# A new order for VectorE's unit, mask and maximum in one pass, and two of four mixes copied by ScalarE

## The chip, the cores and the metric

The kernel runs on one core of a Trainium2 chip. A core has TensorE (PE, matrix products into the PSUM banks), VectorE (DVE), ScalarE (ACT), GpSimd (POOL) and SyncE (SP, which issues DMAs). Each engine runs its own instructions in order and waits on semaphores for the others. The metric is the device time of one execution in microseconds, lower is better.

## What is computed

The reference is a small audio tower on 32 sequences: a depthwise convolution, then four pairs of attention-like and feed-forward-like layers on 64 features. The change is in the last layer, product-key attention with 8 heads and 64 x 64 keys:

```python
sim = jnp.einsum('pbnhd,pkhd->pbnhk', q, pk_keys)          # 2 halves x 64 scores
scores, idx = jax.lax.top_k(sim, 16)                       # best 16 of each half
score = scores[0][..., :, None] + scores[1][..., None, :]  # sums of the two halves
final_scores, pk_idx = jax.lax.top_k(score, 16)            # best 16 sums
final_scores = jax.nn.softmax(final_scores, axis=-1)
k = jnp.einsum('bnhk,bnhkd->bnhd', kv_scores, keys_table[ind])     # same for v
attn = softmax(where(causal, q @ k.T, -max))               # per head, 128 tokens
out  = (attn @ v) @ Wo
```

## The kernel before, in words

The first stage, to about 1727 us, holds all the other layers; the diff does not touch it. The last stage keeps the tokens in 8 groups of 4 sequences (512 tokens, 128 partitions). A unit is one head for one group, so there are 64 units, run as four iterations of a hardware loop over a block of 16 units (`some_units`, L2082). Each block ends when all engines have ended.

In a unit, three of the four sequences take the sum over all 4096 keys as dense products. They are cut into 32 chunks, two per pair, 16 pairs: `p` = 0 to 15. For each pair PE makes the sums of the two half scores with selector matrices (`pe_sum`, L1629, of fp16 values), ScalarE takes the exponential (`act_exp`, L1719), VectorE sets those under the threshold to zero (`dve_weights`, L1763), and PE multiplies by the table's chunk (`pe_product`, L1643), two pairs behind. Two pairs of PSUM banks alternate, so the sums of pair p wait for the weights of pair p - 2.

The fourth sequence takes its 16 rows by gather. VectorE finds their numbers (`dve_chosen_rows`, L1851) and their weights (`dve_row_weights`, L1865). GpSimd issues 16 indirect DMAs (`pool_gather`, L1871), ScalarE scales the rows in the next unit (`act_scale_rows`, L1884, two rows after the exponential of each of eight pairs), GpSimd adds the 16 scaled rows (`pool_sum_rows`, L1894), and PE adds their turned sum into the bank of the products (`pe_turn_row_sum`, L1919).

While unit u runs its pairs, each engine also does the steps before the pairs for unit u + 1 (and scores for u + 2) and the attention for unit u's predecessor, written by hand into the p slots of `some_units`. That order is what the diff changes. GpSimd's program is, per unit: `pool_sum_rows` (it waits for the scaled rows of this unit, and for the second count of `rows_chosen`, which `dve_row_weights` gives), `pool_front` (input and weights of a later unit, L1743), `pool_gather`.

```python
                lay.pool_sum_rows(pool, u)
                if u + 1 < UNITS:
                    lay.pool_front(pool, u + 2, (j * UNITS + u + 3) % groups)
                lay.pool_gather(pool, u, other)
```

The four mixes (`split16`) are the parts of the two half scores, high and low, in the four combinations; the first two come from `dve_split` (L1944), the other two are copies of halves of these (`dve_mixes`, L1957). `dve_masked` (L1979) adds the causal mask to the attention scores in PSUM and writes `msk`, and `dve_attention_max` (L1985) takes the maximum of each row. `link` (L1757) makes VectorE wait for an instruction of its own.

Of the kernel before, what the change touches and what calls it, by code (L numbers as in the profile page):

```python
# [33 lines left out]
GS = 4  # L34
# [1514 lines left out]
class Memory3:  # L1549
# [23 lines left out]
             "probs_turned", "probs_copied", "out", "out_added", "dve", "output_weights", "rows_chosen", "rows_summed",  # L1573
             "rows_sum_turned", "rows_added", "rows_scaled") + tuple(f"row_{r}_gathered" for r in range(TOPK))

# [275 lines left out]
    def dve_chosen_rows(self, v, k, part):  # L1851
        m, s = self.m, self.s
        if part == 0:
            self.link(v, v.tensor_copy(m.places32[:], m.places[:]))
            self.link(v, v.tensor_tensor(m.chosen[:], spread(m.order[:], 1, TOPK), spread(m.places32[:], 2, CANDIDATES),
                                         ALU.is_equal))
        else:
            self.link(v, v.tensor_tensor(m.chosen[:], m.chosen[:], spread(m.row_numbers[:], 1, TOPK), ALU.mult))
            if m.backs:

                v.wait_ge(s["rows_scaled"], TOPK * k)
            self.link(v, v.tensor_reduce(m.rows32[:], m.chosen[:], AX.X, ALU.add))
            v.tensor_copy(m.rows[:], m.rows32[:]).then_inc(s["rows_chosen"], 1)
# [80 lines left out]
    def dve_split(self, v, k, q):  # L1944

        m, s = self.m, self.s
        if k > 1:
            v.wait_ge(s["mixes_in_psum"], 2 * (k - 1))
        by_part = m.split16[:].rearrange("p x b (s i k) -> p x (b s) i k", s=2, i=2)[:, :, 0:2 * DENSE]
        scores = m.sc[:, q, :].rearrange("p (c x k) -> p x c k", x=2, k=PART)[:, :, 0:2 * DENSE]  # L1950
        self.link(v, v.tensor_scalar(by_part[:, 0:2, :, 0, :], scores, SCORE_MIN, None, ALU.max))
        for x in range(2):
            last = v.scalar_tensor_tensor(by_part[:, x, :, 1, :], scores[:, x], SCORE_MIN, by_part[:, x, :, 0, :], ALU.max,
                                          ALU.subtract)
        self.link(v, last)

    def dve_mixes(self, v):  # L1957
        m, s = self.m, self.s
        dense = slice(0, DENSE)
        v.tensor_copy(m.split16[:, 2:4, dense, 0:KEYS], m.split16[:, 0:2, dense, 0:KEYS])  # L1960
        v.tensor_copy(m.split16[:, 2, dense, KEYS:2 * KEYS], m.split16[:, 1, dense, KEYS:2 * KEYS])
        v.tensor_copy(m.split16[:, 3, dense, KEYS:2 * KEYS], m.split16[:, 0, dense, KEYS:2 * KEYS]).then_inc(s["scores_split"], 1)

# [14 lines left out]

    def dve_masked(self, v, k):  # L1979
        m, s = self.m, self.s  # L1980
        v.wait_ge(s["kv_turned"], k)
        v.tensor_tensor(m.msk[:].rearrange("p (b t) -> p b t", b=GS), m.ps[:, 7, :].rearrange("p (b t) -> p b t", b=GS),  # L1982
                        spread(m.w["causal"], 1, GS), ALU.add).then_inc(s["masked"], 1)

    def dve_attention_max(self, v, k):  # L1985
        m, s = self.m, self.s
        v.wait_ge(s["masked"], k)
        self.link(v, v.tensor_reduce(m.amax[:], m.msk[:].rearrange("p (b t) -> p b t", b=GS), AX.X, ALU.max))  # L1988
        v.tensor_scalar(m.amax[:], m.amax[:], -F ** -0.5, None, ALU.mult).then_inc(s["attn_max"], 1)  # L1989
# [13 lines left out]
def first_front(nc, m, lay):  # L2003
# [4 lines left out]
    with nc.Block() as block:  # L2008
# [26 lines left out]
        def _(a):  # L2035
            lay.act_queries(a, 1, 0)
            lay.act_scores(a, 1, 0)
            lay.act_exp16(a, 1)
            lay.act_mixes(a, 1, 0, 0)
            lay.act_factor(a, 1, 0)  # L2040
# [5 lines left out]
        def _(v):  # L2046
# [16 lines left out]
            for second in range(2):  # L2063
                lay.dve_places(v, second)
            for part in range(2):
                lay.dve_chosen_rows(v, 1, part)
# [3 lines left out]
            lay.dve_split(v, 1, 0)  # L2070
            lay.dve_mixes(v)
            lay.dve_factor(v, 1)
# [9 lines left out]
def some_units(nc, m, lay, j):  # L2082
# [6 lines left out]
    with nc.Block() as block:  # L2089
# [21 lines left out]
        def _(pe):  # L2111
            for u in range(UNITS):
                k, other = u + 1, (u + 1) % 2
                for p in range(PAIRS):
                    for c in (2 * p, 2 * p + 1):
                        lay.pe_sum(pe, u, c)
                    for c in (2 * p - LAG, 2 * p + 1 - LAG):
                        if c >= 0:
# [15 lines left out]
                    if p == 14:  # L2134
                        lay.pe_spread_factor(pe, k)
                    if p == 14:
                        lay.pe_turn_row_sum(pe, u)
            for c in range(CHUNKS - LAG, CHUNKS):
# [5 lines left out]
        def _(a):  # L2144
            for u in range(UNITS):
                k, other = u + 1, (u + 1) % 2
                for p in range(PAIRS):
                    lay.act_exp(a, u, p)
                    if p < TOPK // 2:
                        lay.act_scale_rows(a, u, 2 * p)  # L2150
                    if p == 4:
# [7 lines left out]
                    if p in (7, 8):  # L2159
                        lay.act_attention(a, k, p - 7)  # L2160
                    if p == 11:
                        lay.act_probs(a, k)
# [17 lines left out]
        def _(v):  # L2180
            for u in range(UNITS):
                k, other = u + 1, (u + 1) % 2
                for p in range(PAIRS):
                    lay.dve_weights(v, u, p)
                    if p == 0:
                        lay.dve_candidates(v)
                    if p == 1:
                        lay.dve_best16(v, 0)
                        lay.dve_row_numbers(v, (u + 1) % GROUPS == 0)
                    if p == 2:  # L2190
                        lay.dve_kv(v, k, other)
                    if p == 3:
# [6 lines left out]
                    if p == 5:  # L2199
                        lay.dve_masked(v, k)  # L2200
                        lay.dve_less_largest(v, other)
                    if p == 6:
                        lay.dve_attention_max(v, k)
                        lay.dve_less_threshold(v, other)
                        lay.dve_chosen_rows(v, k, 0)
                    if p == 7:
                        lay.dve_split(v, k, other)
                    if p == 8:
                        lay.dve_chosen_rows(v, k, 1)
                        lay.dve_mixes(v)  # L2210
                        lay.dve_factor(v, k)
                        lay.dve_row_weights(v, k)
                    if p in (9, 10):
                        lay.dve_first8(v, k, u % 2, p - 9)
                    if p == 12:
                        lay.dve_key_numbers(v, u % 2, 0)
                    if p in (11, 12):
                        lay.dve_strike8(v, u % 2, p - 11)
                    if p == 13:
                        lay.dve_out(v, k, (j * UNITS + (u + groups - 1)) % groups)  # L2220
                    if p in (14, 15):
                        lay.dve_second8(v, p - 14)
                    if p == 15:
                        lay.dve_key_numbers(v, u % 2, 1)


def last_back(nc, m, lay):
# [3 lines left out]
    with nc.Block() as block:  # L2231
# [17 lines left out]
        @block.vector  # L2249
        def _(v):  # L2250
            lay.dve_kv(v, 1, 1)
            lay.dve_masked(v, 1)
            lay.dve_attention_max(v, 1)
            lay.dve_out(v, 1, lay.groups - 1)
# [197 lines left out]
```

## Time and profile before

| | us |
|---|---|
| median of 3 runs | 4241.4 (4241.04 to 4243.45) |
| profiled execution, whole time | 4239.36 |
| its span, first to last instruction | 4237.6 |
| PE busy | 3598.5 (85%) |
| VectorE busy | 3240.3 (76%) |
| ScalarE busy | 2207.6 (52%) |
| GpSimd busy | 1418.1 (33%) |
| mean granted clock of PE | 0.907 |

The shares are over both stages. GpSimd is idle in the first stage, so its share in the last stage is much higher. A timeline row gives the start, the duration, the engine, the line, the operation, what it writes and reads, and in brackets the idle time ahead of it with what ended it. Engines overlap the end of one instruction with the start of the next, so the distance of two starts is the cost, not the duration.

### The profile page before, as it was taken

How to read it: one execution, taken by the hardware profiler on the slowest of the kernel's cores; microseconds unless marked ns; L12 is line 12 of the kernel's file. 1: busy time of each engine (PE TensorE's matmuls, PEld its weight loads, DVE VectorE, ACT ScalarE, POOL GpSimd, SP SyncE). 2: the span in 40 equal slices, each digit the busy share in tenths (PEclk: the TensorE clock that was granted, in tenths of full speed). 3: DMA queues.
4: the chain of work that ended last, by engine and by line, in shares of the span. 5: the costliest groups of instructions: out<-in, count | busy, mean ns of one | idle time of the engine just before them, and what ended most of it. 6: DMA issues, size and time to landing. Idle time of an engine off the chain costs nothing. (4 is left out here: it accounts for less than half of the span.)

```text
span 4237.6 us, 58175 instructions
## 1 busy us (share of the span) xinstructions
PE 3598.5 (85%) x17882; PEld 2210.5 (52%) x17882; DVE 3240.3 (76%) x10431; ACT 2207.6 (52%) x4733; POOL 1418.1 (33%) x1565
## 2 busy tenths in 40 slices
PE   3688979797979898599898798899799888798896
PEld 2455555555555555355555455555455555455554
DVE  5475756666666766588988789888788898789886
ACT  3334343434343342366666566666566666666664
POOL 0000000000000000266555455556456556465654
PEclk9888879797979899699999899999899999999998
DMA  4000000000000000111111111111011111111112
GB/s 121 7 1 8 1 7 1 7 1 7 1 8 1 8 1 7 38 55 32 33 51 32 30 52 32 34 55 34 25 55 34 53 33 34 50 34 32 54 32 39
DMA packets 56666, 120.35 MB, mean 28 GB/s; under 512 B 27520, under 2 KB 35968, under 8 KB 53888
## 3 DMA queue, kind: packets, MB, share of 16 engines
q0 software_dynamic: 33280, 68.22, 6.4%
q1 hardware_dynamic: 22896, 46.15, 3.6%
q8 instruction: 162, 2.65, 0.3%
q14 instruction: 184, 1.51, 0.1%
q10 hardware_dynamic: 144, 1.82, 0.1%
HBM read 115.06 MB, written 1.05 MB: 27 GB/s over the span
## 5 line engine op out<-in xcount | busy, mean ns | idle before, releaser
L1652 PE MATMUL ps<-wts,table 128*128 128x384 f32 x4096 | 1542.7, 501 | 0.0
L1726 ACT ACTIVATE exps<-ps,shift 128x768 f32<-128x768 f32 x1024 | 920.7, 900 | 816.6 <-PE ps L1638 751.0
L1770 DVE SCALAR_TENSOR_TENSOR wts<-ps,exps 128x768 f32<-128x768 f32 x1024 | 979.0, 956 | 278.3 <-ACT exps L1726 67.1
L1881 POOL DMA_INDIRECT gathered<-table_rows_dram,rows x1040 | 991.8, 954 | 333.7 <-issue 319.8
L1652 PEld LDWEIGHTS ps<-wts,table 128*128 128x128 f32 x4096 | 775.3, 196 | 358.2 <-issue 32.1
L1638 PE MATMUL ps<-mixes,sel 128*128 128x384 f16 x2048 | 522.1, 338 | 223.9 <-DVE wts L1770 148.4
L2423 POOL IOTA order<- 128x54 int32 x1 | 0.2, 168 | 1727.4 <-PEq L2407 1727.4
L1906 POOL TENSOR_TENSOR gathered<-gathered 128x1024 f32<-128x1024 f32 (+2 forms) x192 | 278.7, 1452 | 686.2 <-DVE row_weights L1869 676.2
L1090 PE MATMUL ps<-path,tree_w 128*128 128x512 f16 x2040 | 485.6, 389 | 1.6 <-ACT path L1216 1.1
L1638 PEld LDWEIGHTS ps<-mixes,sel 128*128 128x128 f16 x2048 | 169.9, 102 | 494.9 <-DVE wts L1770 294.1
L1892 ACT ACTIVATE gathered<-gathered,row_weights 128x128 f32<-128x128 f32 x1024 | 362.5, 394 | 69.6 <-DMA gathered<-table_rows_dram,rows 68.0
L1090 PEld LDWEIGHTS ps<-path,tree_w 128*128 128x128 f16 x2040 | 200.5, 101 | 238.8 <-issue 21.6
L1269 DVE TENSOR_TENSOR path<-path,turn 128x2048 f16<-128x2048 f16 x224 | 268.2, 1222 | 43.5 <-PE ps L1090 38.4
L618 DVE TENSOR_TENSOR room<-room,ps 128x512 f32<-128x512 f32 x96 | 65.9, 687 | 138.4 <-PE ps L507 138.4
L1664 PE MATMUL ps<-wo,kvT 64*128 64x64 f32 x520 | 72.5, 280 | 88.0 <-DVE kvT L1977 88.0
L845 ACT ACTIVATE room<-ps,l2max 128x128 f32<-128x128 f32 x256 | 90.4, 370 | 103.2 <-DVE l2max L885 103.2
L1664 PEld LDWEIGHTS ps<-wo,kvT 64*128 64x128 f32 x520 | 63.5, 189 | 127.8 <-DVE kvT L1977 126.0
L512 PE MATMUL ps<-packed,room 128*128 128x64 f32 x768 | 128.9, 327 | 0.0
L512 PEld LDWEIGHTS ps<-packed,room 128*128 128x128 f32 x768 | 116.7, 235 | 21.8 <-issue 21.8
L1228 ACT ACTIVATE product<-ps 128x512 f32<-128x512 f32 x64 | 37.4, 597 | 153.2 <-PE ps L1090 153.1
L568 ACT ACTIVATE room<-ps,packed 128x512 f32<-128x512 f32 x96 | 65.9, 687 | 92.5 <-PE ps L500 92.4
L1614 PEld LDWEIGHTS ps<-ident,split 128*128 128x128 f16 x780 | 68.1, 116 | 81.1 <-issue 51.8
(301 smaller groups left out, 5622.4 us busy)
## 6 DMA issues: line engine op xcount, KB each, us to landing
table<-table_dram SPq DMA_DIRECT2D x9, 2048.0 KB
gathered<-table_rows_dram,rows POOLq DMA_INDIRECT x1040, 2.5
front<-head_dram SPq DMA_DIRECT2D x66, 128.0 KB, 2.1
path<-tree_w_dram SPq DMA_DIRECT2D x16, 512.0 KB, 8.6
room<-win_dram SPq DMA_DIRECT2D x9, 640.0 KB, 3.8
path<-wide_dram SPq DMA_DIRECT2D x1, 1920.0 KB, 12.3
packed<-pack_dram ACTq DMA_DIRECT2D x1, 1774.0 KB, 12.5
wo<-head_dram SPq DMA_DIRECT2D x64, 16.0 KB
```

What stands on the lines that cost most here:

```text
L512: last = pe.matmul(m.ps[:, 2, b * F:(b + 1) * F], act[:, u, b * T:(b + 1) * T], w2[:, u * F:(u + 1) * F], start=False, stop=u == units - 1 ...
L845: a.activation(pr[:, r, b, k, :], m.ps[:, score_bank(i), c * T:(c + 1) * T], ACT.Exp, bias=m.l2max[:, pair, 4 * r + c:4 * r + c + 1], scal ...
L1090: return pe.matmul(m.ps[:, bank[d], :], m.tree_w[:, place, :], m.path[:, path, :], start=first, stop=last)
L1269: ins = v.tensor_tensor(m.path[:, slots(kind, level, at), :], m.path[:, parents, :], spread(m.turn[:, level[-1], :], 1, n), ALU.mult)
L1638: ins = pe.matmul(m.ps[:, c % 4, 0:NDENSE], m.sel[:, e * 128:(e + 1) * 128], m.mixes[:, u % 2, c // SELECTORS, :], start=True, stop=True)
L1652: pe.matmul(m.ps[:, 4 + u % 2, 0:NDENSE], m.table[:, table, c * 128:(c + 1) * 128], m.wts[:, (u * CHUNKS + c) % RING, :], start=c == 0, st ...
L1664: pe.matmul(m.ps[:, 6, b * F:(b + 1) * F], m.kvT[0:F, at], m.wo[:, other, :], start=True, stop=True)
L1726: a.activation(m.exps[:, at, :], m.ps[:, at, 0:NDENSE], ACT.Exp, bias=m.shift[:, 0:1]).then_inc(s["exp"], 1)
L1770: v.scalar_tensor_tensor(m.wts[:, at, :], m.ps[:, sums, 0:NDENSE], 0.0, m.exps[:, sums, :], ALU.is_ge, ALU.mult).then_inc(s["weights"], 1)
L1881: pool.indirect_dma_start(m.gathered[:, place, r, :], None, m.dram["table_rows"], bass.IndirectOffsetOnAxis(m.rows[:, r:r + 1], 0)).then_i ...
L1892: a.activation(row, row, ACT.Copy, scale=m.row_weights[:, r:r + 1]).then_inc(s["rows_scaled"], 1)
L1906: pool.tensor_tensor(first, first, second, ALU.add).then_inc(s["rows_added"], 1)
```

## The change

- VectorE: the mask is added and the maximum taken by four `tensor_tensor_reduce` (one per sequence) in place of one addition and one reduction. `dve_mixes` goes. The steps of a unit stand in other slots: `kv` at p = 1 (was 2), the three parts of `chosen_rows` at p = 9, 10, 11 (were two, at 6 and 8), factor at 8, `row_weights` at 11 (was 8), maxima at 12 (were 9 and 10), strikes at 14 and 15 (were 11 and 12), key numbers at p = 0 of the next unit (were 12 and 15).
- ScalarE: the two other mixes are three copies at p = 9 (`act_more_mixes`). Rows are scaled at p = 1 to 8 (were 0 to 7).
- PE: the turned row sum of a unit is taken at p = 1 of the next (was p = 14 of its own).
- GpSimd and SyncE: nothing.

```diff
@@ -1854,8 +1854,9 @@
             self.link(v, v.tensor_copy(m.places32[:], m.places[:]))
             self.link(v, v.tensor_tensor(m.chosen[:], spread(m.order[:], 1, TOPK), spread(m.places32[:], 2, CANDIDATES),
                                          ALU.is_equal))
+        elif part == 1:
+            self.link(v, v.tensor_tensor(m.chosen[:], m.chosen[:], spread(m.row_numbers[:], 1, TOPK), ALU.mult))
         else:
-            self.link(v, v.tensor_tensor(m.chosen[:], m.chosen[:], spread(m.row_numbers[:], 1, TOPK), ALU.mult))
             if m.backs:
 
                 v.wait_ge(s["rows_scaled"], TOPK * k)
@@ -1952,14 +1953,17 @@
         for x in range(2):
             last = v.scalar_tensor_tensor(by_part[:, x, :, 1, :], scores[:, x], SCORE_MIN, by_part[:, x, :, 0, :], ALU.max,
                                           ALU.subtract)
-        self.link(v, last)
-
-    def dve_mixes(self, v):
-        m, s = self.m, self.s
+        last.then_inc(s["two_mixes_split"], 1)
+
+    def act_more_mixes(self, a, k):
+        m, s = self.m, self.s
+        a.wait_ge(s["two_mixes_split"], k)
+        if k > 1:
+            a.wait_ge(s["mixes_in_psum"], 2 * (k - 1))
         dense = slice(0, DENSE)
-        v.tensor_copy(m.split16[:, 2:4, dense, 0:KEYS], m.split16[:, 0:2, dense, 0:KEYS])
-        v.tensor_copy(m.split16[:, 2, dense, KEYS:2 * KEYS], m.split16[:, 1, dense, KEYS:2 * KEYS])
-        v.tensor_copy(m.split16[:, 3, dense, KEYS:2 * KEYS], m.split16[:, 0, dense, KEYS:2 * KEYS]).then_inc(s["scores_split"], 1)
+        a.copy(m.split16[:, 2:4, dense, 0:KEYS], m.split16[:, 0:2, dense, 0:KEYS])
+        a.copy(m.split16[:, 2, dense, KEYS:2 * KEYS], m.split16[:, 1, dense, KEYS:2 * KEYS])
+        a.copy(m.split16[:, 3, dense, KEYS:2 * KEYS], m.split16[:, 0, dense, KEYS:2 * KEYS]).then_inc(s["scores_split"], 1)
 
     def dve_factor(self, v, k):
 
@@ -1977,15 +1981,14 @@
         v.tensor_tensor(m.kvT[:], m.ps[:, 4 + q, :], m.factorT[:, q, :], ALU.mult).then_inc(s["kv"], 1)
 
     def dve_masked(self, v, k):
+
         m, s = self.m, self.s
         v.wait_ge(s["kv_turned"], k)
-        v.tensor_tensor(m.msk[:].rearrange("p (b t) -> p b t", b=GS), m.ps[:, 7, :].rearrange("p (b t) -> p b t", b=GS),
-                        spread(m.w["causal"], 1, GS), ALU.add).then_inc(s["masked"], 1)
-
-    def dve_attention_max(self, v, k):
-        m, s = self.m, self.s
-        v.wait_ge(s["masked"], k)
-        self.link(v, v.tensor_reduce(m.amax[:], m.msk[:].rearrange("p (b t) -> p b t", b=GS), AX.X, ALU.max))
+        for b in range(GS):
+            at = slice(b * T, (b + 1) * T)
+            last = v.tensor_tensor_reduce(m.msk[:, at], m.ps[:, 7, at], m.w["causal"], 1.0, LOWEST, ALU.add, ALU.max,
+                                          m.amax[:, b:b + 1])
+        self.link(v, last)
         v.tensor_scalar(m.amax[:], m.amax[:], -F ** -0.5, None, ALU.mult).then_inc(s["attn_max"], 1)
 
     def dve_out(self, v, k, group):
@@ -2036,6 +2039,7 @@
             lay.act_queries(a, 1, 0)
             lay.act_scores(a, 1, 0)
             lay.act_exp16(a, 1)
+            lay.act_more_mixes(a, 1)
             lay.act_mixes(a, 1, 0, 0)
             lay.act_factor(a, 1, 0)
             lay.act_mixes(a, 1, 0, 1)
@@ -2062,13 +2066,12 @@
                 lay.dve_best16(v, part)
             for second in range(2):
                 lay.dve_places(v, second)
-            for part in range(2):
+            for part in range(3):
                 lay.dve_chosen_rows(v, 1, part)
             lay.dve_floor(v, 1)
             lay.dve_less_largest(v, 0)
             lay.dve_less_threshold(v, 0)
             lay.dve_split(v, 1, 0)
-            lay.dve_mixes(v)
             lay.dve_factor(v, 1)
             lay.dve_row_weights(v, 1)
             for half in range(2):
@@ -2114,6 +2117,8 @@
                 for p in range(PAIRS):
                     for c in (2 * p, 2 * p + 1):
                         lay.pe_sum(pe, u, c)
+                    if u and p == 1:
+                        lay.pe_turn_row_sum(pe, u - 1)
                     for c in (2 * p - LAG, 2 * p + 1 - LAG):
                         if c >= 0:
                             lay.pe_product(pe, u, c)
@@ -2133,8 +2138,7 @@
                         lay.pe_out(pe, k)
                     if p == 14:
                         lay.pe_spread_factor(pe, k)
-                    if p == 14:
-                        lay.pe_turn_row_sum(pe, u)
+            lay.pe_turn_row_sum(pe, UNITS - 1)
             for c in range(CHUNKS - LAG, CHUNKS):
                 lay.pe_product(pe, UNITS - 1, c)
 
@@ -2146,8 +2150,8 @@
                 k, other = u + 1, (u + 1) % 2
                 for p in range(PAIRS):
                     lay.act_exp(a, u, p)
-                    if p < TOPK // 2:
-                        lay.act_scale_rows(a, u, 2 * p)
+                    if 0 < p <= TOPK // 2:
+                        lay.act_scale_rows(a, u, 2 * p - 2)
                     if p == 4:
                         lay.act_values(a, k)
                     if p == 5:
@@ -2158,6 +2162,8 @@
                         lay.act_scores(a, k, u % 2)
                     if p in (7, 8):
                         lay.act_attention(a, k, p - 7)
+                    if p == 9:
+                        lay.act_more_mixes(a, k)
                     if p == 11:
                         lay.act_probs(a, k)
                     if p in (12, 14):
@@ -2183,12 +2189,15 @@
                 for p in range(PAIRS):
                     lay.dve_weights(v, u, p)
                     if p == 0:
+                        if u:
+                            for second in range(2):
+                                lay.dve_key_numbers(v, other, second)
                         lay.dve_candidates(v)
                     if p == 1:
+                        lay.dve_kv(v, k, other)
                         lay.dve_best16(v, 0)
+                    if p == 2:
                         lay.dve_row_numbers(v, (u + 1) % GROUPS == 0)
-                    if p == 2:
-                        lay.dve_kv(v, k, other)
                     if p == 3:
                         lay.dve_best16(v, 1)
                         lay.dve_places(v, 0)
@@ -2198,30 +2207,30 @@
                         lay.dve_places(v, 1)
                     if p == 5:
                         lay.dve_masked(v, k)
+                    if p == 6:
                         lay.dve_less_largest(v, other)
-                    if p == 6:
-                        lay.dve_attention_max(v, k)
                         lay.dve_less_threshold(v, other)
-                        lay.dve_chosen_rows(v, k, 0)
                     if p == 7:
                         lay.dve_split(v, k, other)
                     if p == 8:
+                        lay.dve_factor(v, k)
+                    if p == 9:
+                        lay.dve_chosen_rows(v, k, 0)
+                    if p == 10:
                         lay.dve_chosen_rows(v, k, 1)
-                        lay.dve_mixes(v)
-                        lay.dve_factor(v, k)
+                    if p == 11:
+                        lay.dve_chosen_rows(v, k, 2)
                         lay.dve_row_weights(v, k)
-                    if p in (9, 10):
-                        lay.dve_first8(v, k, u % 2, p - 9)
                     if p == 12:
-                        lay.dve_key_numbers(v, u % 2, 0)
-                    if p in (11, 12):
-                        lay.dve_strike8(v, u % 2, p - 11)
+                        lay.dve_first8(v, k, u % 2, 0)
+                        lay.dve_first8(v, k, u % 2, 1)
                     if p == 13:
                         lay.dve_out(v, k, (j * UNITS + (u + groups - 1)) % groups)
                     if p in (14, 15):
+                        lay.dve_strike8(v, u % 2, p - 14)
                         lay.dve_second8(v, p - 14)
-                    if p == 15:
-                        lay.dve_key_numbers(v, u % 2, 1)
+            for second in range(2):
+                lay.dve_key_numbers(v, (UNITS - 1) % 2, second)
 
 
 def last_back(nc, m, lay):
@@ -2250,7 +2259,6 @@
         def _(v):
             lay.dve_kv(v, 1, 1)
             lay.dve_masked(v, 1)
-            lay.dve_attention_max(v, 1)
             lay.dve_out(v, 1, lay.groups - 1)
 
 
```

## Rows read from the trace of the kernel before

**Rows 1.** Busy time in stretches: PE, PEld, DVE, ACT, POOL, then granted clock, DMA, GB/s

```profile
2400.00:3000.00 600.00, 531.38 (x2445) 321.80 (x2442) 521.52 (x1819) 380.98 (x772) 347.68 (x380) 0.96 0.14 40
2449.80:2453.20 3.40, 1.41 (x9) 0.86 (x8) 3.26 (x15) 0.09 (x2) 1.37 (x1) 0.99 0.00 0
2453.20:2456.60 3.40, 3.40 (x13) 1.98 (x12) 3.09 (x14) 1.31 (x2) 3.17 (x4) 0.51 0.00 0
```

**Rows 2.** Waits, whole run: engine, line, releaser, us in all, times, longest

```profile
POOL gathered L1906 <- DVE row_weights L1869: 676.2, 64, 23.8
...
ACT gathered L1892 <- DMA gathered<-table_rows_dram,rows: 68.0, 102, 1.8
```

**Rows 3.** Timeline of GpSimd, one unit's additions and gathers

```profile
2416.13 4.51 POOL L1906 TENSOR_TENSOR gathered<-gathered 128x1024 f32<-128x1024 f32 x3 [23.61 <-DVE row_weights L1869]
...
2420.72 0.46 POOL L1910 TENSOR_TENSOR row_sum<-gathered 128x128 f32<-128x128 f32 x1
...
2423.26 1.04 POOL L1881 DMA_INDIRECT gathered<-table_rows_dram,rows  x1 [0.15 <-issue]
...
2442.30 0.95 POOL L1881 DMA_INDIRECT gathered<-table_rows_dram,rows  x1 [0.31 <-issue]
```

**Rows 4.** Timeline of ScalarE, parts of p = 7 and 8 in two units

```profile
2410.04 0.58 ACT L1695 COPY sc<-ps 128x512 f32<-128x512 f32 x1
...
2410.51 0.41 ACT L1734 ACTIVATE probs<-msk,amax 128x128 f32<-128x128 f32 x1
...
2444.89 0.40 ACT L1892 ACTIVATE gathered<-gathered,row_weights 128x128 f32<-128x128 f32 x1 [0.46 <-DMA gathered<-table_rows_dram,rows]
...
2445.97 0.88 ACT L1726 ACTIVATE exps<-ps,shift 128x768 f32<-128x768 f32 x1
```

**Rows 5.** Timeline of VectorE, p = 6 to 8, and the next unit's row_weights

```profile
2408.44 0.17 DVE L1854 CAST places<-places 128x16 f32<-128x16 uint32 x1
...
2408.65 1.06 DVE L1855 TENSOR_TENSOR chosen<-order,places 128x864 f32<-128x864 f32 x1
...
2411.66 0.96 DVE L1770 SCALAR_TENSOR_TENSOR wts<-ps,exps 128x768 f32<-128x768 f32 x1
...
2412.54 1.05 DVE L1858 TENSOR_TENSOR chosen<-chosen,row_numbers 128x864 f32<-128x864 f32 x1
...
2413.62 1.05 DVE L1862 TENSOR_REDUCE rows<-chosen 128x16 f32<-128x864 f32 x1
...
2414.71 0.17 DVE L1863 CAST rows<-rows 128x16 int32<-128x16 f32 x1
...
2414.79 0.25 DVE L1960 COPY split<-split 128x384 f16<-128x384 f16 x1
...
2415.22 0.20 DVE L1968 TENSOR_REDUCE sum<-e 128x4 f32<-128x64 f32 x1
...
2415.75 0.23 DVE L1869 TENSOR_SCALAR row_weights<-e,sum 128x16 f32<-128x16 f32 x1
...
2451.46 0.23 DVE L1869 TENSOR_SCALAR row_weights<-e,sum 128x16 f32<-128x16 f32 x1
```

**Rows 6.** Groups of instructions by shape: count, busy us, mean ns, idle before

```profile
L1982 DVE TENSOR_TENSOR msk<-ps,packed 128x512 f32<-128x512 f32 x65 | 44.2, 680 | 2.2 <-PE ps L1665 2.2
...
L1996 DVE TENSOR_TENSOR outw<-ps,arec 128x256 f32<-128x256 f32 x65 | 27.6, 424 | 5.9 <-PE ps L1681 3.7
...
L1734 ACT ACTIVATION_READ_ACCUMULATOR probs<-msk,amax 128x1 f32 x260 | 49.7, 191 | 0.0
```

**Rows 7.** Timeline, both ends of the stage and one iteration's end

```profile
1777.47 0.96 DVE L1770 SCALAR_TENSOR_TENSOR wts<-ps,exps 128x768 f32<-128x768 f32 x1 [8.42 <-ACT exps L1726]
...
2359.24 4.51 POOL L1906 TENSOR_TENSOR gathered<-gathered 128x1024 f32<-128x1024 f32 x3 [10.36 <-DVE row_weights L1869]
...
2392.91 0.96 DVE L1770 SCALAR_TENSOR_TENSOR wts<-ps,exps 128x768 f32<-128x768 f32 x1 [18.85 <-ACT exps L1726]
...
4188.44 4.52 POOL L1906 TENSOR_TENSOR gathered<-gathered 128x1024 f32<-128x1024 f32 x3 [8.89 <-DVE row_weights L1869]
```

More of the change, by code:

```diff
@@ L1573 @@
              "probs_turned", "probs_copied", "out", "out_added", "dve", "output_weights", "rows_chosen", "rows_summed",
-             "rows_sum_turned", "rows_added", "rows_scaled") + tuple(f"row_{r}_gathered" for r in range(TOPK))
+             "rows_sum_turned", "two_mixes_split", "rows_added", "rows_scaled") + tuple(f"row_{r}_gathered" for r in range(TOPK))
     def __init__(self, m, groups, heads):
```

## Prediction

> **What bounds the kernel now.** I first read the busy times over a steady stretch of the last stage, which is all that the diff touches [rows 1]. In 600 us, PE is busy 531 us and VectorE 522 us, but ScalarE 381 us and GpSimd 348 us. Shares like these say "PE and VectorE are the bound, GpSimd has slack". The waits say otherwise in one place: GpSimd waits 676 us in all for `row_weights`, once per unit, while ScalarE waits for gathered rows only 68 us in 102 places [rows 2]. GpSimd's work is one dependent loop that closes once per unit, so I followed that loop in order of time. On GpSimd [rows 3]: the additions of L1906 start at 2416.13 and the last addition (L1910) at 2420.72, 4.59 later; the first gather at 2423.26, 2.54 later (L1910 and the input part lie between); the sixteenth gather at 2442.30, 19.04 later. On ScalarE [rows 4] the scaling of the sixteenth row starts at 2444.89, 2.59 behind its issue and after a wait for it. On VectorE [rows 5] `row_weights` starts at 2451.46, 6.57 later. From `row_weights` at 2415.75 to the additions it is 0.38. The sum, 0.38 + 4.59 + 2.54 + 19.04 + 2.59 + 6.57 = 35.71 us, is the distance of the two `row_weights`. So this unit already runs with little or no room in the gather loop. The mean unit is longer: one iteration is 611.2 us (a quarter of the 2444.6 worked out below), and without its first 22.8 and last 34.1 that leaves 554.3 for 15 distances, 37.0 each. Some of them hold a stretch of 3.4 us in which PE's granted clock is 0.51, the 1.2 GHz level instead of 2.4, right after one in which PE was busy only 1.41 of 3.40 us [rows 1]. At half speed for 3.4 us PE loses 1.7.
>
> **What the change does to VectorE's own work.** The three mix copies leave VectorE: they take 2415.22 - 2414.79 = 0.43 [rows 5]. Mask and maximum are now one pass over `ps` and `msk` in four instructions of 128 elements. No such instruction is in the trace. A PSUM operand of 512 elements takes 0.680 and one of 256 takes 0.424 [rows 6], 1.0 ns per element, so 128 elements take 0.30, less the 0.09 by which neighbours overlap: 4 x 0.21 = 0.84, plus 0.03 for the link. Before, the two passes took some 0.59 + 0.71 from start to next start, 1.30. I take a saving of 0.47; the bounds are 1.3 saved (they cost nothing) and 1.4 lost (each costs as the whole 0.68). Together VectorE has 0.9 us less per unit. The order is more even: eight maxima, key numbers and strikes go where PE also has long slots, and `chosen`, its product and its sum (1.1 us each) get one slot each, so the 4.2 us slot at p = 8 disappears, and with it the PE wait that precedes the low clock. `kv` at p = 1 instead of 2 should end the wait of PE's attention product for `kvT`. If VectorE and PE were the bound, this would be a gain.
>
> The Trainium skill ("VectorE: DVE Perf Modes", section on two Vector instructions with no wait between them) speaks against the fusion: an operation that also writes out its accumulator is two instructions. ScalarE's accumulating exponentials show such a second record, 0.19 us long [rows 6]; no run here shows it on VectorE. At 0.1 net each, the saving of 0.47 would be near zero.
>
> **What it does to the gather loop.** This is the point that decides. In the loop of 35.71, the last segment runs from the scaling of row 15 to `row_weights`. The change stretches it at both ends. Scaling of rows 14 and 15 goes from p = 7 to p = 8, and `row_weights` from p = 8 to p = 11; GpSimd's program is unchanged and still adds only after `row_weights`, then does the input part, then gathers. Since ScalarE is in order, the exponential of p = 9 stands behind row 15, and VectorE's weights of p = 9, 10 and 11 behind it. From the start of row 15's scaling:
> - ScalarE [rows 4]: the scaling and half of the attention 1.08 (2444.89 to 2445.97), the scores' copy 0.47 (2410.04 to 2410.51), the exponential 0.88 to 0.90 and 0.03 to its reader: 2.48.
> - VectorE, p = 9 [rows 5]: weights 0.88 (2411.66 to 2412.54), cast 0.21 (2408.44 to 2408.65), `chosen` 1.06 and 0.03 to what is linked to it: 2.18.
> - p = 10: weights 0.88, product with the row numbers 1.08 (2412.54 to 2413.62): 1.96.
> - p = 11: weights 0.88, reduction 1.09 (to 2414.71), conversion 0.08 (to 2414.79): 2.05.
>
> That is 8.67 instead of 6.57, and the loop is 35.71 - 6.57 + 8.67 = 37.81, call it **37.8 us per unit**. VectorE's shorter chain does not help, since the saved work lies elsewhere: the stages before p = 9 wait for rows, which arrive one pair per 2.5 us (two gathers of 1.25, since 19.04 / 15 = 1.27), slower than PE and VectorE could go.
>
> **ScalarE's added copies** (`act_more_mixes`, p = 9) lie inside this segment but beside VectorE. The exponential of p = 10 must start 0.93 before VectorE is ready at 2.48 + 2.18 = 4.66, that is by 3.73; that of p = 9 starts at 1.55 and takes 0.80 to the next, so the copies have 1.38. ScalarE's copy of 512 elements takes 0.47 to the next start, and its scaling of 128 is 0.40 long, some 0.3 to the next [rows 4], so for 384, 192 and 192 elements I take 0.4 + 0.33 + 0.33 = 1.1: hidden. Three full ones at 0.58 (1.74) would add 0.36 per unit; at nothing they gain nothing. Both ends are in the range. The turned row sum that PE takes at p = 1 of the next unit has its input ready: 0.38 + 4.59 + 0.46 = 5.4 behind `row_weights`, and four slots of 2 us and more follow first. The moved `key_numbers` (about 1.0 at p = 0) lie where the rows' arrival gives room: those rows bind only from p = 4 or 5. The masked maximum at p = 5 lies there too.
>
> **The sum.** The last stage has four iterations of 16 units, each followed by a drain set by GpSimd. Before: from the first weights at 1777.47 to the last additions at 4188.44, plus the 33.67 from additions to the next iteration's first weights (2359.24 to 2392.91), is 2444.6 us for four [rows 7]. After: in unit 0 the rows are all there, so `row_weights` comes as VectorE allows. It came at 2415.75 - 2392.91 = 22.84; now three more weights (3 x 0.88 = 2.64) precede it and 0.90 goes: 24.6. In unit 15 it is at 24.6 + 15 x 37.8 = 591.6. Adding 0.38 and 33.67 gives 625.7 per iteration and 2502.6 for four, 58.0 more. The profiled execution took 4239.4 (span 4237.6) and the median is 4241.4, 2.0 above: 4239.4 + 58.0 + 2.0 = **4299 us**, 1.4% slower. Start and end of the stage do not change by more than 1 us.
>
> **The rivals.**
> - Faster: rows come in time and VectorE sets the unit. For it speaks that VectorE and PE are the busiest; against it the ScalarE waits and the closed sum of 35.71. The unit would be 35.7 - 0.9 = 34.8 and an iteration 24.6 + 522 + 0.4 + 33.7 = 580.7: 4 x 580.7 = 2322.8, 122 less, 4120 us. It decides only if the loop is 3 us shorter than summed. Chance 0.11.
> - No difference: the loop is about 0.95 us shorter than summed (36.85), since 58.0 / 60 is what one unit would have to give back. Nothing in the rows offers it but earlier landings. 4241 us, chance 0.08.
> - Slower still, by the clock: the uneven pace at p = 5 to 9 leaves PE idle for 1 us or so per slot, and a stretch at 1.2 GHz like that in rows 1 lands on the sums of p = 8 to 11, which feed the segment of 8.67. It costs at most 1.7; some 0.7 of room is there, so 1.0 x 60: 4359 us. It decides if PE's queue then stands full. Chance 0.05.
> - Slower still, by a port: GpSimd's additions used to run beside VectorE's maxima, and would now run beside p = 12 and 13 with the addition into `h_all` (0.42). If that holds one of them back for its whole length, on the loop, it is 0.42 x 60 = 25: 4324 us. Chance 0.07. The Trainium skill ("SBUF — State Buffer", the single rule) states it: a VectorE instruction with two SBUF inputs contends with a GpSimd instruction that reads SBUF. No row of before has the two together on the additions.
>
> The forecast has 0.69, with 4275 to 4325 of its own (0.4 us of loop either way, and the copies' 22). The full range needs the other slower cases and some of the way to no difference: 4260 to 4350. A measurement of this kernel tells about 0.2% (8.5 us) from no change; by that bound faster has 0.11, same 0.08, slower 0.81.
>
> **What would show it.** `row_weights` 37.8 apart in units 1 to 15 with little spread. The waits of ScalarE for gathered rows rise from 68 us to several hundred, mostly for rows 7 to 15. From row 15's scaling to `row_weights`, 8.7. PE's waits for `kvT` and the 2 us wait at p = 9 gone, and the clock no lower than before. A unit under 36 us, or ScalarE not waiting for rows, would prove me wrong; so would copies over 1.4 us at p = 9 for the size.

## The result and the profile after

The changed kernel takes 4326.0 us in the median of four runs, beside 4242.4 for the kernel before: ratio 1.0198, 95% interval 1.0166 to 1.0231. The forecast was 4299 in a range of 4260 to 4350, slower with 0.81. The profiled execution took 4326.1 (span 4324.2), 86.7 us over that of before, where 58.0 had been worked out.

Busy time in the same stretch as in [rows 1] (PE, PEld, VectorE, ScalarE, GpSimd, granted clock, DMA, GB/s):

```profile
2400.00:3000.00 600.00, 513.10 (x2387) 302.68 (x2388) 504.98 (x1830) 396.38 (x811) 334.37 (x367) 0.98 0.14 39
```

Every engine but ScalarE is less busy than before, and PE's clock is higher (0.98, was 0.96). PE and VectorE, the two busiest, have more room, and the kernel is slower. That is what a dependent loop looks like in busy shares. The waits, to be read beside [rows 2]:

```profile
POOL gathered L1907 <- DVE row_weights L1870: 753.2, 64, 26.9
...
ACT gathered L1893 <- DMA gathered<-table_rows_dram,rows: 430.0, 602, 2.6
DVE wts L1770 <- ACT exps L1726: 323.2, 239, 23.9
```

ScalarE's waits for gathered rows rose from 68 us in 102 places to 430 in 602, and VectorE now waits for the exponentials behind them. The sixteenth row alone had to be waited for in 23 of 64 units before, and in 57 now. One turn of the loop, in order of time, from `row_weights` to the next one. VectorE first, then GpSimd, ScalarE and VectorE again, as in [rows 3 to 5]:

```profile
2512.95 0.23 DVE L1870 TENSOR_SCALAR row_weights<-e,sum 128x16 f32<-128x16 f32 x1
```

```profile
2513.33 4.58 POOL L1907 TENSOR_TENSOR gathered<-gathered 128x1024 f32<-128x1024 f32 x3 [10.84 <-DVE row_weights L1870]
2517.98 0.46 POOL L1911 TENSOR_TENSOR row_sum<-gathered 128x128 f32<-128x128 f32 x1
...
2520.66 1.04 POOL L1882 DMA_INDIRECT gathered<-table_rows_dram,rows  x1 [0.30 <-issue]
...
2539.49 0.94 POOL L1882 DMA_INDIRECT gathered<-table_rows_dram,rows  x1 [0.30 <-issue]
```

```profile
2542.14 0.40 ACT L1893 ACTIVATE gathered<-gathered,row_weights 128x128 f32<-128x128 f32 x1 [0.39 <-DMA gathered<-table_rows_dram,rows]
```

```profile
2548.73 0.96 DVE L1770 SCALAR_TENSOR_TENSOR wts<-ps,exps 128x768 f32<-128x768 f32 x1
2549.61 1.04 DVE L1863 TENSOR_REDUCE rows<-chosen 128x16 f32<-128x864 f32 x1
2550.68 0.17 DVE L1864 CAST rows<-rows 128x16 int32<-128x16 f32 x1
2550.77 0.23 DVE L1870 TENSOR_SCALAR row_weights<-e,sum 128x16 f32<-128x16 f32 x1
```

The segments are 0.38 + 4.65 + 2.68 + 18.83 + 2.65 + 8.63 = 37.82 us. In the forecast's order they were 0.38, 4.59, 2.54, 19.04, 2.59 and 8.67. The last one, which the change stretches, is 8.63 in every unit to 0.01. Over the 60 distances inside the four blocks, the median is 37.98 and the mean 38.20, because a few are long. The mean segments are 0.37, 4.65, 2.67, 19.08, 2.79 and 8.63. This is the longest kind of unit, on GpSimd, and then ScalarE's scaling of row 15:

```profile
2709.91 1.03 POOL L1882 DMA_INDIRECT gathered<-table_rows_dram,rows  x1 [0.30 <-issue]
2712.78 0.94 POOL L1882 DMA_INDIRECT gathered<-table_rows_dram,rows  x1 [1.83 <-issue]
...
2730.26 0.94 POOL L1882 DMA_INDIRECT gathered<-table_rows_dram,rows  x1 [0.30 <-issue]
```

```profile
2733.83 0.40 ACT L1893 ACTIVATE gathered<-gathered,row_weights 128x128 f32<-128x128 f32 x1 [1.29 <-DMA gathered<-table_rows_dram,rows]
```

The second gather starts 2.87 after the first (1.34 in the unit above), and row 15 is scaled 3.57 behind its issue (2.65 above). That is some 2.4 us, all of it on the loop. It comes once per block at this size, in the eighth unit. The held second gather stands in the same unit of the kernel before, where the unit (36.6 to 37.4 us) is no longer than its neighbours. What holds it was not found.

The new and moved instructions by shape: count, busy us, mean ns, idle ahead. To be read beside [rows 6]:

```profile
L1989 DVE CUSTOM_DVE_ANT_0 msk<-ps,packed 128x128 f32<-128x128 f32 x260 | 59.4, 285 | 2.2 <-PE ps L1665 2.2
...
L1989 DVE DVE_READ_ACCUMULATOR2_ANT amax<- 128x1 f32 x260 | 21.6, 83 | 0.0
...
L1964 ACT COPY split<-split 128x384 f16<-128x384 f16 x65 | 32.6, 501 | 1.6 <-DVE split L1954 1.6
...
L1966 ACT COPY split<-split 128x192 f16<-128x192 f16 x65 | 22.9, 353 | 0.0
```

### The profile page after: what moved, and what is told of

The parts are those of the page before. It is cut to its first block and busy times, and to the rows that moved or that the text cites. A ratio compares the mean times of both kernels' runs of the same rounds, so it can differ in the third digit from the quotient of the medians.

```text
span 4324.2 us, 58629 instructions
## 1 busy us (share of the span) xinstructions
PE 3579.5 (83%) x17882; PEld 2168.5 (50%) x17882; DVE 3215.1 (74%) x10626; ACT 2288.1 (53%) x4928; POOL 1427.1 (33%) x1565
## 3 DMA queue, kind: packets, MB, share of 16 engines
q8 instruction: 162, 2.65, 0.3%
## 5 line engine op out<-in xcount | busy, mean ns | idle before, releaser
L1652 PE MATMUL ps<-wts,table 128*128 128x384 f32 x4096 | 1506.2, 491 | 0.0
L1726 ACT ACTIVATE exps<-ps,shift 128x768 f32<-128x768 f32 x1024 | 909.0, 894 | 449.2 <-PE ps L1638 448.9
L1652 PEld LDWEIGHTS ps<-wts,table 128*128 128x128 f32 x4096 | 755.3, 192 | 342.1 <-issue 10.7
L1638 PE MATMUL ps<-mixes,sel 128*128 128x384 f16 x2048 | 511.8, 333 | 236.2 <-DVE wts L1770 149.0
L1893 ACT ACTIVATE gathered<-gathered,row_weights 128x128 f32<-128x128 f32 x1024 | 402.7, 399 | 438.7 <-DMA gathered<-table_rows_dram,rows 430.0
L1269 DVE TENSOR_TENSOR path<-path,turn 128x2048 f16<-128x2048 f16 x224 | 268.3, 1223 | 43.4 <-PE ps L1090 38.4
L1600 PE MATMUL ps<-front,queries 64*128 64x128 f32 x528 | 78.1, 289 | 81.7 <-ACT queries L1690 81.7
L1600 PEld LDWEIGHTS ps<-front,queries 64*128 64x128 f32 x528 | 65.2, 191 | 122.6 <-ACT queries L1690 120.4
L1228 ACT ACTIVATE product<-ps 128x512 f32<-128x512 f32 x64 | 37.4, 597 | 154.7 <-PE ps L1090 154.6
L1786 DVE MATCH_REPLACE8 rest<-top,sc 128x64 f32<-128x64 f32 x528 | 104.5, 209 | 0.0
```

The lines of the kernel that those rows point to most:

```text
L1269: ins = v.tensor_tensor(m.path[:, slots(kind, level, at), :], m.path[:, parents, :], spread(m.turn[:, level[-1], :], 1, n), ALU.mult)
L1600: last = pe.matmul(m.ps[:, 6, b * 128:(b + 1) * 128], m.queries[0:F, place, b * T:(b + 1) * T], m.front[0:F, 128:256], start=True, stop=True)
L1638: ins = pe.matmul(m.ps[:, c % 4, 0:NDENSE], m.sel[:, e * 128:(e + 1) * 128], m.mixes[:, u % 2, c // SELECTORS, :], start=True, stop=True)
L1652: pe.matmul(m.ps[:, 4 + u % 2, 0:NDENSE], m.table[:, table, c * 128:(c + 1) * 128], m.wts[:, (u * CHUNKS + c) % RING, :], start=c == 0, st ...
L1726: a.activation(m.exps[:, at, :], m.ps[:, at, 0:NDENSE], ACT.Exp, bias=m.shift[:, 0:1]).then_inc(s["exp"], 1)
L1786: last = v.match_replace(out=m.rest[:, i, :], in_to_replace=m.top[:, i, 0:8], in_values=self.scores_by_half(q)[:, i, :], imm_value=LOWEST)
```

## The experiments

Two theories stood against each other. **Loop:** GpSimd's gathers, row 15, the slots up to `row_weights` and GpSimd's additions close a loop that sets the unit. **VectorE:** its new order or new instructions make the unit long, and the waits for rows only follow. Every ratio below is to the kernel before on the same chip, with its 95% interval. "Unit" is the distance of two `row_weights` inside a block in the profiled execution. The kernel before has a median of 4231 us on the chip of e1 to e4 and of 4238 to 4242 on that of the others, so a difference of two medians from different chips is good to some 10 to 15 us.

**e1, the row choice one slot earlier** (changed kernel).

```diff
                     if p == 8:
                         lay.dve_factor(v, k)
+                        lay.dve_chosen_rows(v, k, 0)
                     if p == 9:
-                        lay.dve_chosen_rows(v, k, 0)
+                        lay.dve_chosen_rows(v, k, 1)
                     if p == 10:
-                        lay.dve_chosen_rows(v, k, 1)
-                    if p == 11:
                         lay.dve_chosen_rows(v, k, 2)
                         lay.dve_row_weights(v, k)
```

> The changed kernel with the three parts of chosen_rows at p = 8, 9, 10 and row_weights at p = 10, one slot earlier. Theory (the gather loop sets the unit): from the scaling of row 15 to row_weights it takes 2.48 + 1.96 + 2.05 = 6.5 us instead of 8.63, so the distance of row_weights falls from 38.2 to about 36.1 and row_weights of unit 0 comes 2 us earlier: 4 x (2.1 + 15 x 2.13) = 136 us less, about 4190. Rival (VectorE's new order or its new instructions make the unit long, the waits for rows only follow): VectorE does the same work in nearly the same order, so within 15 us of the changed kernel, 4311 to 4341.

4190.9 us, 0.9899 (0.9858 to 0.9941). From row 15 to `row_weights` it is 6.52, and the median unit 35.89 (after: 37.98). The loop theory holds; the other falls, since VectorE's instructions are the same.

**e2, rows scaled at p = 0 to 7** as in the kernel before.

```diff
-                    if 0 < p <= TOPK // 2:
-                        lay.act_scale_rows(a, u, 2 * p - 2)
+                    if p < TOPK // 2:
+                        lay.act_scale_rows(a, u, 2 * p)
```

> The changed kernel with the rows scaled at p = 0 to 7 again, all else as changed. Theory (the gather loop): rows arrive no earlier, and one more slot stands between row 15 and row_weights. The segment is 1.08 + 0.93 + 1.41 (p = 8) + 6.19 = 9.6 instead of 8.63, so 1.0 us per unit more, about 4385. Rival (the later scaling is what costs, since it delays the rows): faster than the changed kernel by some 2 us per unit, about 4200.

4411.5 us, 1.042 (1.037 to 1.047), slower still. The segment is 10.19, 0.6 more than summed, and the median unit 39.56. The 0.6 is the slot p = 8, which lasts 2.04 and not 1.41: on ScalarE the copy of the scores and the second half of the attention stand between the exponentials of p = 8 and 9. The later scaling is not what costs; the slots that follow row 15 are.

**e3, the input part ahead of the additions** on GpSimd.

```diff
-                lay.pool_sum_rows(pool, u)
                 if u + 1 < UNITS:
                     lay.pool_front(pool, u + 2, (j * UNITS + u + 3) % groups)
+                lay.pool_sum_rows(pool, u)
```

> The changed kernel with GpSimd's input part (2.1 us) ahead of its wait for row_weights and the additions, not behind them. Theory (the gather loop): 2.1 us leave the loop, the distance of row_weights falls from 38.2 to 36.1, 60 x 2.1 = 126 us less, about 4200. Rival (VectorE's new order is the bound): GpSimd waits 753 us in all, so nothing changes, 4326 +- 10.

4208.2 us, 0.995 (0.9928 to 0.9971), median unit 36.0. Two us of GpSimd's work, moved out of the loop into its own idle time, give back 118 us (105 by the ratios), though GpSimd is the least busy engine.

**e4, additions that do not wait for `row_weights`.**

```diff
         pool.wait_ge(s["rows_scaled"], TOPK * (u + 1))
-
-        pool.wait_ge(s["rows_chosen"], 2 * u + 2)
```

> The changed kernel; GpSimd's additions no longer wait for row_weights, only for the scaled rows. Theory (the gather loop): additions and input part (7.2 us) run beside VectorE's p = 9 to 11, the loop shrinks to 8.6 + 0.3 + 18.9 + 2.6 = 30.4 and no longer binds; the unit is then VectorE's, 34.8 by the forecast's second case, and the tail of a block loses 5.4. 4 x (25.9 + 15 x 34.8 + 28.6) = 2306 against 2530 now: about 4100. Rival (VectorE's order): the unit stays at 38 and only the tail goes, about 4304. A third possibility: additions beside VectorE's work on chosen slow both, then 4120 to 4160.

4110.0 us, 0.9708 (0.9668 to 0.9748), unit 34.97 with hardly any spread. The loop no longer binds: ScalarE waits for no row. But the additions now run beside VectorE's work of p = 8 to 10, and this is VectorE's timeline there, with GpSimd's beside it:

```profile
2454.82 0.21 DVE L1970 TENSOR_REDUCE sum<-e 128x4 f32<-128x64 f32 x1
2455.07 0.18 DVE L1971 RECIPROCAL sum<-sum 128x4 f32<-128x4 f32 x1
2455.28 1.46 DVE L1972 TENSOR_TENSOR factor<-sum,efloor 128x4 f32<-128x4 f32 x1
...
2457.53 0.58 DVE L1854 CAST places<-places 128x16 f32<-128x16 uint32 x1
```

```profile
2454.36 5.43 POOL L1905 TENSOR_TENSOR gathered<-gathered 128x1024 f32<-128x1024 f32 x3 [5.83 <-ACT gathered L1893]
...
2460.26 1.44 POOL L1748 COPY x<-input_all 128x512 f16<-128x512 f16 x1
```

A product of four elements takes 1.46 us instead of 0.16. It ends at 2456.74, when the first addition (2454.36, 2.36 long) does. The reduction and the reciprocal ahead of it are not held. The cast of 16 elements takes 0.58 instead of 0.17, to the end of the second addition. The other way round, the third addition starts 0.02 behind VectorE's `chosen` and takes 1.63 instead of 0.73, and the copy of `x` 1.44 instead of 0.61; to the last addition it is 5.5 instead of 4.6. Below I call this holding "the port", after the forecast's rival; what the traces show is the holding.

**e5, both cheaper parts undone**: the mixes as three `v.tensor_copy` at p = 8, and

```diff
-        for b in range(GS):
-            at = slice(b * T, (b + 1) * T)
-            last = v.tensor_tensor_reduce(...)
-        self.link(v, last)
+        self.link(v, v.tensor_tensor(m.msk[:]..., m.ps[:, 7, :]..., spread(m.w["causal"], 1, GS), ALU.add))
+        self.link(v, v.tensor_reduce(m.amax[:], m.msk[:]..., AX.X, ALU.max))
```

> The changed kernel with both of its cheaper parts undone: the two other mixes are VectorE's three copies again (at p = 8) and mask and maximum are two passes again (at p = 5). VectorE has 0.9 us more per unit. Theory (the gather loop sets the unit, and these slots lie where VectorE waits for rows): no difference from the changed kernel, 4326 +- 10. Rival (VectorE's work sets the unit): 0.9 x 64 = 58 us more, 4384.

4320.7 us, 1.0197 (1.018 to 1.0214): no difference from the changed kernel. What the change saves on VectorE (0.9 us by the forecast) is worth nothing under this loop.

**e6, e4 with the mixes back on VectorE at p = 8.**

> As e4 (additions do not wait for row_weights; unit 34.97, 4110), with the three mix copies back on VectorE at p = 8. Theory (with the loop relieved VectorE sets the unit): now their 0.43 us count, 64 x 0.43 = 28 more, 4138. If something else holds the unit at 34.97 (PE, or the additions' port beside factor and chosen): less than 10 more.

4233.6 us, 0.999 (0.9981 to 1.0): 124 more than e4, where 28 was expected. The copies by shape, then one of them and the additions beside it:

```profile
L1960 DVE COPY split<-split 128x384 f16<-128x384 f16 x63 | 125.2, 1988 | 0.0
...
L1962 DVE COPY split<-split 128x192 f16<-128x192 f16 x63 | 79.2, 1258 | 0.0
```

```profile
2474.80 1.97 DVE L1960 COPY split<-split 128x384 f16<-128x384 f16 x1
```

```profile
2474.29 4.50 POOL L1905 TENSOR_TENSOR gathered<-gathered 128x1024 f32<-128x1024 f32 x3 [5.94 <-ACT gathered L1893]
```

The 384-element copy takes 1.99 us instead of 0.25, the last 1.26 instead of 0.21. In the unit above, the first starts at 2474.80 and the second at 2476.69, just as GpSimd's first addition (2.36 long) ends. On ScalarE (e4) these copies are not held. The clock is not the cause: 26 of the 60 units have a short stretch at 1.2 GHz, and they take 36.87 us in the median like the 34 without one.

**e7, e4 with mask and maximum in two passes.**

> As e4, with mask and maximum as two passes again. Measured in the changed kernel the four fused instructions cost 0.96 us from first to the scaling of amax, the two passes 1.30 plus a link: 0.4 us more per unit, 64 x 0.4 = 26 more, 4136. If p = 5 has room behind ScalarE or PE: less than 10 more.

4116.8 us, 0.9717 (0.9701 to 0.9733): 7 more than e4, which the intervals do not tell from none, so the second case came. The slot p = 5 lasts 2.39 instead of 1.91, but p = 8 only 2.25 instead of 2.70, as the factor product then starts later beside the same addition and is held for 1.00 in the median instead of 1.46. The unit is 35.07. The fused pass is cheaper by itself, and most of it was given back at the port.

**e8, e1 and e3 together.**

> The changed kernel with e1 and e3 together: chosen_rows at p = 8, 9, 10, row_weights at p = 10, and GpSimd's input part ahead of the additions, which still wait for row_weights. Theory (loop): 38.2 - 2.13 - 2.1 = 34.0 for the loop, and no additions beside VectorE's chosen, where in e4 they held a factor instruction for 1.44 us instead of 0.16. VectorE's own chain is 33.2 plus some waits. 4 x (23.9 + 15 x 34.1 + 33.9) = 2277 against 2530: about 4073, 35 below e4. Rival (VectorE with its waits on PE is at 35 in any case): 4 x (23.9 + 15 x 35 + 33.9) = 2331, about 4127.

4075.9 us, 0.9623 (0.9607 to 0.9639), median unit 34.05. With the additions behind `row_weights` again they run beside VectorE's maxima, and no small instruction is held. What is left is 0.49 instead of 0.42 for the addition into `h_all`, and 0.52 instead of 0.46 for the last of GpSimd's additions.

**e9, the kernel before with e3's edit.**

> The kernel before with GpSimd's input part ahead of its wait and the additions. Its loop falls from 35.1 at the least (35.7 in the unit of rows 3 to 5) to 33.0. Theory: VectorE's slots (34.1 us in all), its waits on PE and the stretches at 1.2 GHz set the old unit, and the loop only touched it, so 0 to 20 us less, 4220 to 4241. Rival (the loop already set the old kernel too): 2.1 x 60 = 126 less, 4115.

4256.8 us, 1.0025 (1.0007 to 1.0042): no gain, and some 15 us over the kernel before, outside the 4220 to 4241 that I expected. The rival's 4115 falls. ScalarE no longer waits for rows (0.5 us in all), but there are now 57 short stretches at 1.2 GHz in the 64 units, against 43 in the kernel before, and the median unit is 37.5. In the kernel before, the 40 of 60 units with such a stretch take 37.3 us in the median and the 20 without one 35.9; in e9 it is 53 with 37.5 and 7 with 36.0. Each stretch starts within 1.4 us of the end of PE's 2 us wait, which every one of these units has. So the loop only touched the old unit, and a stretch at 1.2 GHz goes with some 1.5 us of it. How VectorE and PE share the rest no run takes apart.

**e10, e8 with rows scaled at p = 2 to 9.**

```diff
-                    if 0 < p <= TOPK // 2:
-                        lay.act_scale_rows(a, u, 2 * p - 2)
+                    if 1 < p <= TOPK // 2 + 1:
+                        lay.act_scale_rows(a, u, 2 * p - 4)
```

> e8 with the rows scaled at p = 2 to 9 (one slot later still). Theory (the loop counts the slots between row 15 and row_weights): the segment falls from 6.52 to 0.31 + 0.91 (ScalarE's copies) + 0.93 + 2.05 = 4.2, the loop from 34.1 to 31.8, under VectorE's 33.2 plus some waits, so VectorE sets the unit at 33.4 to 33.8: 4045 to 4060. Rival (scaling later delays what hangs on the rows): slower than e8's 4076.

4059.2 us, 0.9567 (0.953 to 0.9605), unit 33.95 in the median (33.46 to 34.15): the fastest kernel here, 267 under the changed one. The segment is 4.7, where 4.2 was expected, and the unit 0.15 over its range, but ScalarE waits for the sixteenth row in 2 units only, so the loop no longer binds. As in e8, no short stretch at 1.2 GHz is left; only the drains at the ends of the blocks have one.

**e11, e8 with the mixes on VectorE at p = 8.**

> e8 with the two other mixes as VectorE's copies at p = 8. No additions of GpSimd run beside them here, so if what e6 lost (124 us) came from GpSimd's additions holding the copies, the copies take their 0.43 us again: 0.2 us more on the loop, 4076 to 4100. If VectorE's 0.43 us are what e6 lost by another way (PE's order, the clock), about as much again is lost here, 4170 or more.

4098.2 us, 0.966 (0.9621 to 0.9698): 22 more than e8. The three copies take 0.28, 0.27 and 0.25 us in the mean. With no addition beside them they are not held, so what e6 lost was the port.

**e12, the kernel before with e4's edit.**

> The kernel before with additions that do not wait for row_weights (the edit of e4). Theory: units as before (37.0 mean), and only the tail of each block loses 5.4 us, 22 in all, 4200 to 4220; beside e4's 4110 it shows what the new order, the fused pass and ScalarE's copies are worth once the loop is out of the way, about 100 us. If additions beside VectorE's copies hold them, as in e6, it is up to 2.5 us per unit longer, 4300 or more.

4308.8 us, 1.0144 (1.0106 to 1.0182), unit 38.4: my first number missed, the second case came. VectorE at p = 6, then GpSimd:

```profile
2458.26 0.35 DVE L1940 TENSOR_TENSOR sc<-sc,floor 128x192 f32<-128x192 f32 x1
2458.64 2.21 DVE L1854 CAST places<-places 128x16 f32<-128x16 uint32 x1
2460.88 1.06 DVE L1855 TENSOR_TENSOR chosen<-order,places 128x864 f32<-128x864 f32 x1
```

```profile
2458.43 5.44 POOL L1904 TENSOR_TENSOR gathered<-gathered 128x1024 f32<-128x1024 f32 x3 [8.81 <-ACT gathered L1892]
```

It was not the mix copies but a cast of 16 elements, 2.21 us instead of 0.17, held from 2458.64 to the end of the first addition. `chosen`, which reads two SBUF inputs, then starts 0.01 ahead of the second addition, and that takes 2.17 instead of 1.27. The 31 units with a stretch at 1.2 GHz take 38.4 like the other 29. The same edit that gains some 210 us in the new order loses some 65 in the old: what it meets on VectorE decides.

## Why the forecast was right, and what was mis-sized

- **The mechanism** was right, and e1, e2, e3 and e5 show it from four sides: shortening the loop at VectorE or at GpSimd gives the time back, one more slot behind row 15 costs more, and VectorE's own savings have no price.
- **The stretched segment** was forecast at 8.67 and is 8.63. One turn of the loop was forecast at 37.8, and the one shown above is 37.82. That close a match is partly luck: in that turn GpSimd's segments are 0.2 longer than forecast and the gathers 0.2 shorter.
- **The size** was 29 us short. The term at fault is "15 x 37.8", which was taken from one unit. The mean is 38.20, 0.39 more in each of 60, some 24 us. Half of the 0.39 is the landing of the sixteenth row (2.79 in the mean, forecast 2.59), which is over 3.3 in ten units, and the loop has no slack to take that up. Another 0.13 is GpSimd's input part: the forecast read it as 2.54 in the first unit of a block, and it is 2.68 in all others, before and after. The rest is 0.06 in the additions and 0.04 in the gathers, with 0.04 less in the stretched segment. The other 5 us are the start of a block: `row_weights` of unit 0 comes at 25.2 to 26.7, forecast 24.6.
- **A coincidence**: the port rival's 4324 lies 2 us from the result, and it is not what happened. The result also lies 1 us outside the 4275 to 4325 of the forecast's own case, and inside the full range. The clock rival's 4359 stood outside that range although its chance was counted in.
- **ScalarE's copies** start 0.40 and 0.25 apart and take 0.91 in all, forecast 1.1, inside the 1.38 that were free.
- **The fused pass** is 4 x 0.21 as forecast, and the slot p = 5 is 0.48 shorter in e4 than in e7, forecast 0.47. The Trainium skill's rule of a second instruction for the accumulator ("VectorE: DVE Perf Modes", two Vector instructions with no wait between them) is borne out, 260 records of 0.083 us, but they lie inside the overlap of their neighbours: the custom instructions start 0.21 apart.
- **The port** case was right in its mechanism and small here. The addition into `h_all` went from 0.425 to 0.548 us, and the third of GpSimd's additions from 0.727 to 0.788. Only the latter is on the loop: 0.06 x 60 = 4 us, not 25.
- **The faster case** needed the loop out of the way. Its 34.8 was the closed loop of one unit less 0.9, not a sum of VectorE's work, and e4's 34.97 agrees by luck: it holds 1.7 us of held product and cast. With the loop relieved and no small instruction held the unit is 33.95 (e10). The 34.05 of e8 is still the loop's.
- **The clock** did what was expected of it and brought nothing under this loop. PE's longest wait was 2.0 us in every unit and is now 1.3 in the median, over 1.5 in 8 of 60. There are 8 short stretches at 1.2 GHz instead of 43, and the units that have one take 37.96 us in the median, the others 37.99.
- The parts of the change are not bad in themselves. With the row choice one slot earlier (e8) they are together 4.0% faster than e9, which has the same edit on GpSimd: 0.9623 over 1.0025. Somewhat under half of that goes with the stretches at 1.2 GHz, which e8 does not have: an estimate from e9's own units, 1.5 us in 53 of 60, is 80 of the 181 us. No run takes the new order of VectorE and the fused pass apart.

## What to carry to other kernels

Before moving steps in a hand-written order, close the dependent loops from unit to unit and add up their segments; an engine that is a third busy can set the time, and the price of a move is the slots that it puts between two links of such a loop. A loop with no slack pays each late landing in full, so size it by the mean over many units, not by a good one. Then look at what VectorE and GpSimd will run at the same time: place GpSimd's long additions beside VectorE's maxima and reductions, not beside its casts, copies and two-input products.

## What the runs showed of the hardware

A VectorE instruction of 4 or 16 elements can take 1.5 to 2.2 us beside a GpSimd addition over SBUF. It starts at once by the record, and ends when GpSimd's instruction ends, so the profile shows the holding as busy time and not as a wait. Held were a fp16 copy (0.25 to 1.99 in e6), a cast (0.17 to 2.21 in e12, to 0.58 in e4) and a product with two SBUF inputs (0.16 to 1.46 in e4); a reduction, a reciprocal, the maxima (none over 0.23 in any run) and the weights, which have one input in PSUM (none over 0.96), were not. GpSimd's addition is held too when it starts second (0.73 to 1.63 in e4, 1.27 to 2.17 in e12). The Trainium skill ("SBUF — State Buffer", the single rule) says that whoever issues first holds the shared pair for the whole instruction, that GpSimd's reads contend with two-input VectorE instructions, and that a copy or cast can take both ports as well; the traces agree.

ScalarE's copies of the same data were never held: 0.50 and 0.35 in the changed kernel, where no addition runs beside them, and 0.51 and 0.36 in e4, where one always does. Moving them there is worth some 120 us where GpSimd adds beside them (e6 over e4), 22 where it does not (e11 over e8), and nothing under the changed kernel's loop (e5).
